# A two-layer selective-scan kernel: widening u by DMA into SBUF instead of by TensorE into PSUM, with four PSUM banks for the side products

## What was changed

`widen_u` moves from TensorE's program to SyncE's: a DMA spreads u from SBUF into a new SBUF tile `uw` of two buffers, right behind the widening of delta. The selection matrix `sel` and the PSUM tile UX go; the two banks of UX go to the jobs (`BANKS` 2 to 4), and the RNN's sums use banks of PA and PY instead. `ACT_LAG` goes from 3 to 4 and the room that the plan gives to side products at a step changes. `ddiag` is kept for one layer instead of two and is loaded again when the layer changes. In SyncE's program the loads of B for the next unit go ahead of the last widening of u. `make_u` on GpSimd waits for the transfers instead of the matmuls.

```diff
-ACT_LAG = 3
+ACT_LAG = 4
-BANKS = 2
+BANKS = 4
 def room(step):
     if step % 16 in (0, 2):
         return 0.1
     if step % 16 == 1:
         return 1.7
-    return 1.1 if step % 16 in (3, 12) else 1.2 if step % 4 == 3 else 2.1
+    return 1.1 if step % 16 == 12 else 2.0
...
-        sel = sb(top, "sel", [P, 4, P])
-        ddiag = sb(top, "ddiag", [P, NL, ET, P])
+        ddiag = sb(top, "ddiag", [P, ET, P])
+            uw = sb(st, "uw", [P, 2, TC])
         PD = psum("PD", [P, BANKS, TC])
-        UX = psum("UX", [P, 2, TC])
...
+            def widen_u(k):                                   # SyncE
+                s, ct = divmod(k, NCT)
+                et, q = divmod(ct, 4)
+                wait(sp, "u_ok", ET * s + et + 1)
+                wait(sp, "bx_ok", 2 * (k - 1))
+                sp.dma_start(uw[:, k % 2, :], u[CH * q:CH * q + CH, et % 2, :].unsqueeze(1).broadcast_to([CH, SG, TC])).then_inc(uw_in[k % 2], 16)
+            def load_ddiag(unit):
+                wait(sp, "dd_ok", ET * unit)
+                sp.dma_start(ddiag[:], a["ddiag"][layer(unit)]).then_inc(ddiag_in, 16)
...
             widen_delta(0)
+            widen_u(0)
             widen_delta(1)
+            widen_u(1)
             for s in range(NU):
                 upto = pace(beside(s))
                 for ct in range(NCT):
                     upto(4 * ct + 3)
                     if NCT * s + ct + 2 < NCT * NU:
                         widen_delta(NCT * s + ct + 2)
+                        if ct == NCT - 1:
+                            for h in range(2):
+                                load_b(s + 1, h)
+                        widen_u(NCT * s + ct + 2)
                 if s + 1 < NU:
                     for h in range(2):
-                        load_b(s + 1, h)
-                    for h in range(2):
                         load_c(s + 1, h)
+                    if changes(s + 1):
+                        load_ddiag(s + 1)
+                upto(NG)
...
-            def widen_u(k):                                   # TensorE
-                s, ct = divmod(k, NCT)
-                et, q = divmod(ct, 4)
-                wait(pe, "u_ok", ET * s + et + 1)
-                wait(pe, "bx_ok", 2 * (k - 1))
-                pe.matmul(UX[:, k % 2, :], sel[:, q, :], u[:, et % 2, :], start=True, stop=True).then_inc(S["ux_ok"], 1)
...
             def main(s, step):
-                if step % 4 == 3:
-                    k = NCT * s + step // 4 + 2
-                    if k < NCT * NU:
-                        widen_u(k)
...
             def bx_pair(pair):                                # VectorE
-                wait(dve, "ux_ok", k + 1)
+                dve.wait_ge(uw_in[k % 2], 16 * (k // 2 + 1))
                 wait(dve, "scan", 2 * pair - 4)
-                dve.tensor_tensor(bx[:, pair % 3], UX[:, k % 2, :].unsqueeze(1).broadcast_to([P, 2, TC]), brep[:, h:h + 2, :],
+                dve.tensor_tensor(bx[:, pair % 3], uw[:, k % 2, :].unsqueeze(1).broadcast_to([P, 2, TC]), brep[:, h:h + 2, :],
                                   ALU.mult).then_inc(S["bx_ok"], 1)
...
             def make_u(e):                                    # GpSimd
-                wait(pool, "ux_ok", 4 * (e - 1))
+                if e >= 2:
+                    for k in (4 * e - 6, 4 * e - 5):
+                        pool.wait_ge(uw_in[k % 2], 16 * (k // 2 + 1))
```

More of the change, by code:

```diff
@@ L380, in build @@
         winx_in, winz_in, wout_in, cdiag_in = sem("winx_in"), sem("winz_in"), sem("wout_in"), sem("cdiag_in")
-        wx_in, wdt_in, acol_in = sem("wx_in"), sem("wdt_in"), sem("acol_in")
+        wx_in, wdt_in, acol_in, ddiag_in = sem("wx_in"), sem("wdt_in"), sem("acol_in"), sem("ddiag_in")
+        uw_in = [sem("uw_in0"), sem("uw_in1")]
         w1_in, w2_in = sem("w1_in"), sem("w2_in")
@@ L389, in build @@
         S = {name: sem(name) for name in (
-            "setup", "acol_ok", "a_ok", "scan", "bx_ok", "ux_ok", "u_ok", "keep", "mul", "sums", "dd_ok", "gate", "z_ok",
+            "setup", "acol_ok", "a_ok", "scan", "bx_ok", "u_ok", "keep", "mul", "sums", "dd_ok", "gate", "z_ok",
             "hist", "raw", "xc_ok", "relu_ok", "exp_ok", "log_ok", "delta_ok", "ms_sum", "ms_eps", "ms_pow", "ms_ok",
@@ L424, in job_psum, with step_bank @@
             return PD[:, JOB[name] % BANKS, :]
+        def step_bank(n):
+            return (PA[:, 2, 0:DT * NSEG], PY[:, 0:DT * NSEG])[n % 2]
         def take(ins, name):
@@ L707, in _ @@
             load_wdt(0)
-            for dst, name in ((sel, "sel"), (gather, "gather"), (ddiag, "ddiag"), (wiT, "wiT")):
+            for dst, name in ((gather, "gather"), (wiT, "wiT")):
                 sp.dma_start(dst[:], a[name]).then_inc(w_in[1], 16)
+            load_ddiag(0)
             load_winz(0)
@@ L878, in beside @@
                     yield from job(s, name)
-            def widen_u(k):
-                s, ct = divmod(k, NCT)
-                et, q = divmod(ct, 4)
-                wait(pe, "u_ok", ET * s + et + 1)
-                wait(pe, "bx_ok", 2 * (k - 1))
-                pe.matmul(UX[:, k % 2, :], sel[:, q, :], u[:, et % 2, :], start=True, stop=True).then_inc(S["ux_ok"], 1)
             def keep_skip(e):
-                l, et = layer(e // ET), e % ET
+                et = e % ET
                 wait(pe, "gate", e)
-                pe.matmul(PY[:], ddiag[:, l, et, :], xc[:, xslot(e // ET, et), :], start=True, stop=True).then_inc(S["dd_ok"], 1)
+                pe.wait_ge(ddiag_in, 16 * layer_loads(e // ET))
+                pe.matmul(PY[:], ddiag[:, et, :], xc[:, xslot(e // ET, et), :], start=True, stop=True).then_inc(S["dd_ok"], 1)
             def sum_states(e, j):
@@ L917, in _ @@
                 straight(job(-1, name))
-            pe.wait_ge(w_in[1], 16 * 4)
-            widen_u(0)
-            widen_u(1)
+            pe.wait_ge(w_in[1], 16 * 2)
             for s in range(NU):
@@ L955, in _, with sums_of @@
                 straight(job(-1, ("wi", last, m)))
+            def sums_of(n, m):
+                return step_bank(n)[:, m * NSEG:(m + 1) * NSEG]
             def expert(n):
@@ L989, in _ @@
                     for m in range(DT):
-                        pe.matmul(UX[:, n, m * NSEG:(m + 1) * NSEG], ident[:], xi[:, :, m, j % NT, j // NT, :], start=(m == 0), stop=False,
+                        pe.matmul(sums_of(n, m), ident[:], xi[:, :, m, j % NT, j // NT, :], start=(m == 0), stop=False,
                                   skip_group_check=True)
@@ L1001, in _ @@
                         h = hprev[:, k, 0:NSEG] if second and j == 0 else hs[:, :, k, (j - 1) % NT, (j - 1) // NT, :]
-                        mm = pe.matmul(UX[:, n % 2, m * NSEG:(m + 1) * NSEG], whT[:, k, m * P:(m + 1) * P], h, start=False, stop=(k == DT - 1),
+                        mm = pe.matmul(sums_of(n, m), whT[:, k, m * P:(m + 1) * P], h, start=False, stop=(k == DT - 1),
                                        skip_group_check=True)
@@ L1028, in _ @@
                     pe.wait_ge(fin_mul, c - 2)
-                F = (PD, UX, PA)[c % 3]
+                F = (PD[:, 0:2], PD[:, 2:4], PA[:, 0:2])[c % 3]
                 for t in range(NT):
@@ L1296, in _ @@
                     act.wait_ge(shift_ok, 1)
-                sums = UX[:, n % 2, 0:DT * NSEG].rearrange("p (m c k) -> p m c k", m=DT, k=SPC)
+                sums = step_bank(n).rearrange("p (m c k) -> p m c k", m=DT, k=SPC)
                 if n < SEGL - 2 + VERIFY:
@@ L1543, in load_sums @@
                 dve.wait_ge(rnn_tanh, n)
-                dve.tensor_copy(UX[:, n % 2, 0:DT * NSEG].rearrange("p (m c k) -> p m c k", m=DT, k=SPC), state(xi, j)).then_inc(pre_ok, 1)
+                dve.tensor_copy(step_bank(n).rearrange("p (m c k) -> p m c k", m=DT, k=SPC), state(xi, j)).then_inc(pre_ok, 1)
             def gelu_take(m):
@@ L1620, in _ @@
             for c in range(NCH):
-                F = (PD[:], UX[:], PA[:, 0:2])[c % 3]
+                F = (PD[:, 0:2], PD[:, 2:4], PA[:, 0:2])[c % 3]
                 dve.wait_ge(fin_tr, c + 1)
@@ L1718, in split @@
         return w.reshape(w.shape[:-2] + (w.shape[-2] // P, P, w.shape[-1]))
-    sel = np.zeros((P, 4, P), np.float32)
-    for q in range(4):
-        sel[:, q, :] = part[:, None] == CH * q + part[None, :] // SG
     gather = (part[:, None] // SG == np.arange(CH)[None, :]).astype(np.float32)
@@ L1727, in laid_out @@
     cdiag = np.zeros((NL, P, ET, KC, P), np.float32)
-    ddiag = np.zeros((P, NL, ET, P), np.float32)
+    ddiag = np.zeros((NL, P, ET, P), np.float32)
     for n in range(P):
         cdiag[:, n, :, :, n] = x["L0_attn_conv_w"].reshape(NL, ET, P, KC)[:, :, n]
-        ddiag[n, :, :, n] = x["L0_attn_Dp"].reshape(NL, ET, P)[:, :, n]
+        ddiag[:, n, :, n] = x["L0_attn_Dp"].reshape(NL, ET, P)[:, :, n]
     vectors = dict(norm_w=x["L0_attn_norm_w"], conv_b=x["L0_attn_conv_b"], f1b=x["L0_ffn_b1"][EXPERT],
@@ L1734, in laid_out @@
     a = dict(
-        L0_attn_x=x["L0_attn_x"], ident=np.eye(P, dtype=np.float32), sel=sel, gather=gather,
```

(1 more changed line is left out.)

## The computation

```python
# x: (1, 4096, 256). Two Mamba layers (ED = 512, 16 states), an expert FFN, a tanh RNN, an 8-expert FFN
def _mamba_block(x, norm_w, Win, conv_w, conv_b, Wx, Wdt, bdt, A_log, Dp, Wout):
    xn = x * rsqrt(mean(x * x, -1) + EPS) * norm_w
    xc, z = split(xn @ Win.T, 2)
    xc = silu(causal_conv4(xc) + conv_b)
    dt, Bm, Cm = split(xc @ Wx.T, [DT_RANK, DT_RANK + D_STATE])
    delta = softplus(dt @ Wdt.T + bdt)
    deltaA = exp(delta[..., None] * -exp(A_log))
    BX = (delta * xc)[..., None] * Bm[:, :, None, :]          # u = delta * xc
    hs = associative_scan(_scan_op, (deltaA, BX))             # h[t] = deltaA[t] h[t-1] + BX[t]
    y = einsum('bln,blen->ble', Cm, hs) + Dp * xc
    return (y * silu(z)) @ Wout.T

xn = layernorm(x)
s = two residual layers of _mamba_block(xn);  g = silu(ffn(xn));      x = x + s * g
xn = layernorm(x)
s = tanh_rnn(xn);  g = silu(gelu_expert_ffn(xn));                     return x + s * g
```

## The kernel as it stood

| | before |
|---|---|
| time, median of 3 (lowest to highest) | 2279.67 us (2274.05 to 2279.93) |
| profiled execution, own time | 2279.78 us |
| profiled execution, span | 2278.0 us |
| TensorE (PE) busy | 1851.8 us, 81% |
| VectorE (DVE) busy | 1987.9 us, 87% |
| ScalarE (ACT) busy | 1414.0 us, 62% |
| GpSimd (POOL) busy | 1504.2 us, 66% |
| DMA, mean moved | 99 GB/s, 225.47 MB |
| mean granted TensorE clock | 0.912 |

### Its profile

How to read it: one execution, slowest core, us unless ns; L and a number is a source line. 1 busy time by engine, 2 the same in 40 slices (tenths; PEclk the granted TensorE clock), 3 DMA queues, 4 the chain that set the end, 5 groups by cost and what they waited for, 6 DMA issues and landing times. The chain is left out here.

```text
span 2278.0 us, 24816 instructions
## 1 busy us (share of the span) xinstructions
PE 1851.8 (81%) x6578; PEld 889.4 (39%) x6578; DVE 1987.9 (87%) x1977; ACT 1414.0 (62%) x2154; POOL 1504.2 (66%) x1190
## 2 busy tenths in 40 slices
PE   5797769789897889789887898878896898777794
PEld 2343323334443344334433344333433344233484
DVE  0799999989998899888998899988999899998655
ACT  3666656658665676757666576747767476655421
POOL 0667777867776687776767677766877677775400
PEclk9798989899998999989998999989998899977897
DMA  3223232523324242423334243242324232244242
GB/s 118 76 70 97 69 107 56 156 66 121 92 71 150 77 125 82 145 82 94 82 107 137 65 144 86 79 134 89 104 81 153 66 80 70 47 127 157 80 123 93
DMA packets 107527, 225.47 MB, mean 99 GB/s; under 512 B 10286, under 2 KB 30510, under 8 KB 105596
## 3 DMA queue, kind: packets, MB, share of 16 engines
q1 hardware_dynamic: 107388, 223.87, 33.9%
HBM read 131.03 MB, written 25.69 MB: 69 GB/s over the span
## 5 line engine op out<-in xcount | busy, mean ns | idle before, releaser
L1350 DVE TENSOR_TENSOR_SCAN ring<-PA,carry,bx 128x512 f32<-128x512 f32 x1024 | 1258.3, 1269 | 94.5 <-ACT PA L1254 84.2
L1648 POOL TENSOR_TENSOR ring<-ring,crep 128x1024 f32<-128x1024 f32 x512 | 1208.8, 2361 | 40.9
L1254 ACT ACTIVATE PA<-dx,acol 128x512 f32<-128x512 f32 x1024 | 690.4, 687 | 530.7 <-DVE ring L1350 477.6
L1338 DVE TENSOR_TENSOR bx<-UX,brep 128x1024 f32<-128x1024 f32 x512 | 617.2, 1207 | 90.2 <-PE UX L885 70.3
L1645 POOL COPY carry<-ring 128x2 f32<-128x2 f32 x512 | 108.8, 212 | 457.9 <-DVE ring L1350 454.2
L885 PE MATMUL UX<-u,sel 128*128 128x512 f32 x512 | 285.4, 642 | 51.1 <-POOL u L1636 38.0
L897 PE MATMUL PY<-ring,gather 128*32 128x512 f32 x2048 | 268.3, 646 | 52.7 <-POOL ring L1648 52.7
L792 PE MATMUL PD<-xc,cdiag 128*128 128x512 f32 x512 | 258.9, 637 | 43.5 <-ACT xc L1165 34.0
L792 PE MATMUL PD<-xT,w 128*128 128x512 f32 x352 | 167.4, 608 | 15.7 <-ACT gb L1208 8.5
L803 PE MATMUL PD<-w,hid 128*128 128x256 f32 x704 | 175.5, 385 | 0.0
L792 PEld LDWEIGHTS PD<-xc,cdiag 128*128 128x128 f32 x512 | 102.2, 205 | 186.9 <-issue 186.9
(11 more groups left out here) (148 smaller groups left out, 1686.8 us busy)
## 6 DMA issues: line engine op xcount, KB each, us to landing
dx<-delta SPq DMA_DIRECT2D x256, 256.0 KB, 4.2
brep<-bc_d SPq DMA_DIRECT2D x64, 256.0 KB, 3.8
crep<-bc_d SPq DMA_DIRECT2D x64, 256.0 KB, 3.6
cdiag<-in_cdiag SPq DMA_DIRECT2D x14, 1024.0 KB, 6.0
p<-in_L_attn_x SPq DMA_DIRECT2D x16, 512.0 KB, 5.0
w<-in_h1w SPq DMA_DIRECT2D x16, 512.0 KB, 4.4
w<-in_h2w SPq DMA_DIRECT2D x16, 512.0 KB, 5.4
winx<-in_winT SPq DMA_DIRECT2D x14, 512.0 KB, 4.7
```

The costliest lines, as they stand in the source:

```text
L1254: act.activation(PA[:, g % 3, :], dx[:, k % 3, :], ACT.Exp, scale=acol[:, layer(s), i:i + 1]).then_inc(S["a_ok"], 1)
L1338: dve.tensor_tensor(bx[:, pair % 3], UX[:, k % 2, :].unsqueeze(1).broadcast_to([P, 2, TC]), brep[:, h:h + 2, :], ALU.mult).then_inc(S["bx_ ...
L1350: dve.tensor_tensor_scan(ring[:, g % RING, :], PA[:, g % 3, :], bx[:, g // 2 % 3, g % 2, :], carry[:, layer(s), i:i + 1], ALU.mult, ALU.ad ...
L1648: pool.tensor_tensor(ring[:, g:g + 2, :], ring[:, g:g + 2, :], crep[:, h:h + 2, :], ALU.mult).then_inc(S["mul"], 1)
```

## Measured

New time over old: 1.0757, so slower.

The changed kernel takes 2451.33 us (median of 4, 2449.44 to 2452.58) against 2279.8 us: 1.0757 times as long, 95% interval 1.0737 to 1.0776.

A forecast was written before the change was run, and what follows sets the result against it. The prediction took VectorE to set the pace, its own work unchanged. From 2280 us it took off 35 us of idle time and added 45 us for SyncE's transfers and queue, giving 2290 us, range 2228 to 2360.

The forecast's parts named there:

- VectorE sets the pace through the units: Middle of the kernel: VectorE limits, idle only 76.1 us in 1,700 by the scans' rows; TensorE, relieved of 285.4 us, does not.
- VectorE's own work stays as it is: bx product on VectorE: both operands in SBUF leave its time unchanged, from a same-size product at 1202 ns against 1207 ns.
- 30 us of waits for the matmul: VectorE's bx product: about 30 us of idle time behind the matmul that widens u can be won.
- part of the 83 us of waits for ScalarE: VectorE's idle time behind ScalarE, about 83 us, taken as mostly table loads and long activations: part can be won.
- The transfer and SyncE's ordered queue cost 45 us: SyncE's queue: one boundary wait of 2 us and one queue delay of 1 us net on 15 units, 45 us.
- step 3: VectorE's idle time: waits for the widened u and part of those for ScalarE are won, 35 us in all.
- Both places that were forecast: Late u at unit boundaries, wait up some 3.5 us; SyncE's in-order queue behind a store, 8 us delay costing VectorE 3 us.
- at the strongest 2230 us on the other side: Freed TensorE with four banks finishes side products early, queue never blocks, waits shrink by 50 us: 2230 us; faster 0.37.
- step 4: SyncE's queue: late transfers of u and ordered issue add 45 us over 15 units.

## Afterwards

### Why the kernel became slower, and where the prediction failed

**The main cause is where VectorE's product of u by B (the bx product) reads u: from SBUF instead of PSUM. How u gets there is the smaller part.** With u in SBUF both inputs of the product lie in SBUF, and then VectorE and GpSimd hold each other up until the one that started first has ended. GpSimd's product by C, 2.4 us long, runs once for every bx; where it starts first, bx waits for its end and is recorded with up to 3.34 us instead of 1.20. The mean rose from 1207 to 1601 ns over 512 products, 201.1 us on the engine that sets the pace. Two runs show the cause from both sides: the kernel before with only the operand put into SBUF took 2399.3 us instead of 2278.4, bx 1558 ns; the move alone (with two banks, the old lag and plan, but with the reload of `ddiag` and the earlier loads of B) took 2469.5 us, and with the operand read from a constant PSUM tile instead, all transfers kept, 2326.1 us, bx 1202 ns. And with GpSimd's product cut to one column of each tile the changed kernel took 2303.9 us, bx 1239 ns.

The Trainium skill, "SBUF — State Buffer", section "Who interferes with whom", states this rule: "A DVE instruction with two SBUF inputs contends with a GpSimd instruction that reads SBUF", while one with at most one SBUF input, outside the modes that use both ports, does not, and the lock is exclusive, so that issue order decides who waits. The traces agree: 1202 to 1207 ns with one operand in PSUM, 1558 to 1601 ns with both in SBUF, and 150 long bx that each end 1.08 us after the GpSimd instruction that they found running. One row is left over: in the kernel before, a TENSOR_SCALAR with one SBUF input of four columns was recorded with 0.75 us from 477.60, and GpSimd's product ended at 478.32. Whether the exception for those modes is why, no run here shows.

**Step by step:**

1. *VectorE sets the pace through the units.* Right: in the changed kernel the span grew by 171.7 us, VectorE's busy time by 195.6 us less 23.9 us of idle time, while TensorE shed 178.5 us of busy time and nothing came of it.
2. *VectorE's own work stays as it is, since a product of two SBUF tiles took 1202 ns against 1207.* Wrong, and this is the step that failed. The two numbers were right, but the mean of a few clean cases was read as if it would hold for every bx. Those products come straight behind a scan, at the moment at which GpSimd is released, and start first; the price of them stood in GpSimd's rows of the same trace, where the carry copy beside such a product took 1.10 us instead of 0.19, and in a small VectorE product of two SBUF tiles that took 1.82 us instead of 0.14 because GpSimd was first. In the changed kernel 81 bx come directly behind an addition or a gate that reads PSUM and find GpSimd at work; they make 123 of the 201 us. Another 70 come behind a scan, like the clean cases, but GpSimd, itself held up (busy 1919 us instead of 1504), is still in an earlier instruction; they make 67 us. The term was set at 0 and measured +195.6 us of busy time.
3. *30 us of waits for the matmul and part of the 83 us of waits for ScalarE can be won, 35 us in all.* Waits for ScalarE fell by 56.3 us (84.2 to 27.9), more than the term allowed; but in large part this is the other side of the loss. With only the operand moved into SBUF, and nothing done for ScalarE, they fell to 48.1 us: a slower VectorE waits less. What the four banks, the lag and the plan gave on their own was 18 us (2469.5 to 2451.3).
4. *The transfer and SyncE's ordered queue cost 45 us, from which the 30 us of waits for the matmul of step 3 come off: 15 us net.* The mechanism was right and the size too small. With every transfer made and bx reading PSUM the kernel took 48 us more than before, net of the matmul's waits, about three times the 15; that 48 is near 45 is chance. In the changed kernel, without the start, the waits for the widened u are 85.0 us where 45 were forecast, and the 29.4 us of waits for the matmul are gone. One input was misread: 642 ns is one of the two matmul instructions of a widening (512 rows for 256 widenings, 1.12 us for the two), so a transfer of 4.2 us is some 3.1 us later and not 3.5. Both places that were forecast occur. Early in a unit, where the widening is issued behind other loads, 13 waits make 58.1 us; near the end of a unit, where the queue waits to store B and C, 7 waits make 14.4 us. One more wait, of 12.5 us in the last unit, was not forecast: there the widening is issued behind seven loads of 512 KB for the RNN.
5. *Predicted 2290 us, and at the strongest 2230 us on the other side; measured 2451.3 us.* Steps 3 and 4 made up the sum, and step 4 was some 33 us too low in net; the term that decided was not in it, and the range up to 2360 us had no room for it.

One of the waits early in a unit: the timeline of SyncE's queue and then of VectorE in the changed kernel.

```profile
742.85 5.59 SPq L497 DMA_DIRECT2D crep<-bc_d  x4
748.48 0.59 SPq L573 DMA_DIRECT2D ddiag<-in_ddiag  x1
749.31 0.33 SPq L595 DMA_DIRECT2D p<-x_d  x1
749.68 0.43 SPq L596 DMA_DIRECT2D p<-g_d  x1
750.17 0.42 SPq L526 DMA_DIRECT2D w<-in_h1w  x1
750.64 0.43 SPq L533 DMA_DIRECT2D w<-in_h2w  x1
...
752.99 0.55 SPq L486 DMA_DIRECT2D uw<-u  x1
```

```profile
742.41 2.62 DVE L1352 TENSOR_TENSOR bx<-uw,brep 128x1024 f32<-128x1024 f32 x2
...
755.41 0.66 DVE L1370 TENSOR_TENSOR zs<-PY,zs 128x512 f32<-128x512 f32 x1
761.41 1.23 DVE L1352 TENSOR_TENSOR bx<-uw,brep 128x1024 f32<-128x1024 f32 x1 [5.34 <-DMA uw<-u]
```

The buffer of `uw` is free at 745.03, when the second of the two bx ends, but the widening is issued only at 752.99, 8 us later: the queue first waits for GpSimd's products before it can load C, then issues the reload of `ddiag` and four loads of 512 KB each. VectorE gets u 8.4 us after its issue (752.99 to 761.41), where the median from issue to landing is 3.6 us, and idles for 5.34 us. That these issues are what delays it is read from the order of the queue; no run moved them.

One of the waits near the end of a unit, in the same order:

```profile
857.07 0.33 SPq L505 DMA_DIRECT2D bc_d<-dbc  x1
...
859.12 0.55 SPq L486 DMA_DIRECT2D uw<-u  x1
```

```profile
864.97 1.33 DVE L1352 TENSOR_TENSOR bx<-uw,brep 128x1024 f32<-128x1024 f32 x1 [2.46 <-DMA uw<-u]
```

Here the buffer is free at 852.88, and the queue stands behind a store that ScalarE's result releases only at 857.07.

The lower granted clock (0.832 against 0.912) is not the cause of the slow bx: with the operand alone moved into SBUF it was 0.903, and bx was as slow; with the transfers and bx reading PSUM it was 0.866, and bx was fast. It goes with a less busy TensorE, 68% of the span against 81%. Whether it adds a few microseconds through the waits for TensorE was not separated.

### What to carry to other kernels

Before an operand of a busy VectorE instruction moves from PSUM to SBUF, ask whether it becomes the second SBUF input, and what GpSimd does at that time: here a copy in PSUM was worth its matmul for the place alone (121 us). To see whether two engines exclude each other, read minimum, median and maximum and both engines' rows at the same moment; a clean mean on one side only says which of them came first. And relieving an engine that doesn't set the pace pays little: with 178.5 us off TensorE, the four banks, the later evictions and the new plan together gained 18 us.

### What the hardware showed that was not expected

- The exclusion lasts until the first instruction has ended, and goes both ways: bx up to 3.34 us for 1.20 us of work, a GpSimd copy of two columns 1.10 us for 0.19.
- The scan reads one tensor from PSUM, one from SBUF and its initial value from SBUF. It was not touched: 1249 to 1289 ns before and 1249 to 1284 ns after, though GpSimd's product ran beside it.
- A lengthening of 190 us on the engine that sets the pace lengthened the kernel by 121 us: 68.5 us less idle time stood against it.
